# Projections of a one-core attention and expert layer: normalised rows transposed by DMA transfers from DRAM in place of TensorE

**Profiler page.** The page is one execution under the profiler, slowest core; times in us unless marked ns, Lnnn a source line. Parts: engine busy times, 40 slices in busy tenths (PEclk is TensorE's granted clock), DMA queues, the critical chain, the costliest instruction groups (busy, mean ns, idle before and its releaser), DMA issues. The chain is left out here.

```text
span 2169.7 us, 56004 instructions
## 1 busy us (share of the span) xinstructions
PE 1902.9 (88%) x20908; PEld 881.6 (41%) x20909; DVE 1651.9 (76%) x2078; ACT 1554.7 (72%) x3228; POOL 845.1 (39%) x1299
## 2 busy tenths in 40 slices
PE   5885599999999999999999999999999799999940
PEld 3553133333333333333333333333333588888840
DVE  6666989999899988898988989899894244434447
ACT  4663088888888888888888888888889555555520
POOL 4222032222423323333333243432423577777740
PEclk9998599999999999999999999999999899999975
DMA  5775202021220211303202033020200445555549
GB/s 170 238 237 138 35 7 39 7 39 19 33 45 8 46 28 26 51 8 46 36 18 45 6 53 52 9 46 5 46 17 7 145 142 161 176 154 179 153 154 351
DMA packets 126026, 172.31 MB, mean 79 GB/s; under 512 B 23653, under 2 KB 93806, under 8 KB 125808
## 3 DMA queue, kind: packets, MB, share of 16 engines
q1 hardware_dynamic: 99440, 125.13, 23.9%
q0 software_dynamic: 17920, 35.82, 5.6%
q10 hardware_dynamic: 8448, 8.39, 1.1%
HBM read 108.68 MB, written 62.14 MB: 79 GB/s over the span
## 5 line engine op out<-in xcount | busy, mean ns | idle before, releaser
L974 ACT ACTIVATE prob<-pS 128x512 f32<-128x512 f32 (+3 forms) x2560 | 1204.2, 535 | 204.8 <-PE pS L1031 170.0
L907 DVE TENSOR_REDUCE part_max<-pM 128x2 f32<-128x1024 f32 (+1 forms) x1024 | 1161.1, 1186 | 111.2 <-PE pM L1003 96.8
L1052 PE MATMUL pO<-prob,v_op 128*32 128x256 f32 (+1 forms) x9216 | 711.2, 380 | 27.0 <-ACT oT_sb L953 26.8
L1031 PE MATMUL pS<-q_op,k_op 50*128 50x512 f16 (+3 forms) x2560 | 523.3, 355 | 38.3 <-ACT prob L974 38.1
L1003 PE MATMUL pM<-k_op,q_op 48*128 48x512 f16 (+3 forms) x2560 | 482.8, 354 | 41.4 <-DVE part_max L907 27.8
L859 POOL TENSOR_SCALAR_AFFINE_SELECT prob<-prob 128x512 f32<-128x512 f32 x256 | 163.1, 637 | 577.0 <-ACT prob L974 575.9
L1031 PEld LDWEIGHTS pS<-q_op,k_op 50*128 50x128 f16 x2560 | 148.0, 93 | 539.4 <-ACT prob L974 485.6
L1052 PEld LDWEIGHTS pO<-prob,v_op 128*32 128x32 f32 x9216 | 183.5, 108 | 337.7 <-issue 169.2
L1531 PE MATMUL pGU<-xgT,v_low 128*128 128x256 f16 x1728 | 202.7, 274 | 2.6 <-ACT xgT L1442 2.4
L1531 PEld LDWEIGHTS pGU<-xgT,v_low 128*128 x1728 | 169.2, 98 | 32.6 <-issue 4.3
L825 POOL DMA_INDIRECT slot_d<-token_now,slot_now x128 | 131.7, 1029 | 114.3 <-POOL token_now L823 52.1
(11 more groups left out here) (167 smaller groups left out, 1411.6 us busy)
## 6 DMA issues: line engine op xcount, KB each, us to landing
split_d<-parts SPq DMA_DIRECT2D x64, 256.0 KB, 2.5
ys<-y_d SPq DMA_DIRECT2D x32, 512.0 KB, 10.8
q_op<-split_d SPq DMA_DIRECT2D x96, 128.0 KB
k_op<-split_d SPq DMA_DIRECT2D x96, 128.0 KB
x_sb<-in_L_attn_x SPq DMA_DIRECT2D x16, 512.0 KB, 5.3
stage<-in_L_ffn_gate_up_proj SPq DMA_DIRECT2D x32, 256.0 KB, 3.3
xn_d<-xn_parts SPq DMA_DIRECT2D x16, 512.0 KB, 6.0
o_d<-oT_sb SPq DMA_DIRECT2D x256, 32.0 KB
```

The source lines that it names most:

```text
L907: nc.vector.tensor_reduce(part_max[c % 2][:, :, pairs[0], qt % QT, slot], pM[bank][:, :, 0:w], AX.X, ALU.max).then_inc(bank_read[bank], 1)
L974: nc.scalar.activation(prob[s % RING][:, h, w0:CH], pS[score_bank(GH * s + h)][:, w0:CH], ACT.Exp, scale=kappa).then_inc(exp_done, 1)
L1031: nc.tensor.matmul(pS[score_bank(GH * s + h)][:, w0:CH], k_op[u][rows, i, kt * P:(kt + 1) * P], q_op[u][rows, i, c * CH + w0:(c + 1) * CH] ...
L1052: last = nc.tensor.matmul(pO[h * VW:(h + 1) * VW, w0:w1], v_op[u][:, kt, h, :], prob[s % RING][:, h, w0:w1], start=kt == 0 and x == 0, sto ...
```

**Old kernel.**

| | before |
|---|---|
| median time | 2174.44 us (2172.12 to 2175.36, 3 runs) |
| the profiled execution: its own time | 2171.69 us |
| the profiled execution: span | 2169.7 us |
| PE busy | 1902.9 us (88%) |
| DVE busy | 1651.9 us (76%) |
| ACT busy | 1554.7 us (72%) |
| POOL busy | 845.1 us (39%) |
| mean DMA rate over the span | 79 GB/s |

**Computes.**

```python
def reference(x, w_qkv, w_o, gate_w, gate_up_proj, down_proj):
    xn = layernorm(x, axis=-1)          # x: 4 x 2048 x 256, float32
    return x + attn(xn, w_qkv, w_o) + ffn(xn, gate_w, gate_up_proj, down_proj)

# attn: 16 heads of 16, causal softmax, output projection
# ffn: 8 experts, each token goes to its best 2, silu(gate) * up, then down
```

**Modification.** After the first block TensorE transposes nothing. SyncE's queue waits until both parts of a block are stored in DRAM and issues four transposing transfers, one for each part and half of the 256 columns, each 512 rows by 128 float16 values, straight into `xT`. They also wait until the V products of two blocks earlier have read the same `xT`. VectorE's norm and ScalarE's square root run two blocks ahead in place of one, and the loads of x four ahead. SyncE's program is unrolled over the 16 blocks. The first block is transposed as before.

```diff
--- before.py
+++ after.py
@@ -280,6 +280,8 @@
         stage_read = sem("stage_read")
         xT_done = sem("xT_done")
         xT_copied = sem("xT_copied")
+        xT_loaded = [sem(f"xT_loaded{u}") for u in range(2)]
+        COLUMNS = 16 * 2 * KC
         qk_done = sem("qk_done")
         hi_done = sem("hi_done")
         lo_done = sem("lo_done")
@@ -329,23 +331,51 @@
             for u in range(2):
                 load_chunk(sp, gate_up, down, 0, u, stage[u], stage_loaded[u])
 
-            def step(n, u, k):
-                if not (isinstance(n, int) and n >= NBLK - 2):
-                    sp.wait_ge(xn_done, n + 1)
-                    sp.dma_start(x_sb[u][:, :, :], x_t[bass.ds(n + 2, 1)].squeeze(0)).then_inc(x_loaded[u], 16)
+            def load_x(n, u):
+                sp.wait_ge(xn_done, n - 1)
+                sp.dma_start(x_sb[u][:, :, :], x_t[bass.ds(n, 1)].squeeze(0)).then_inc(x_loaded[u], 16)
+
+            def store_xn(n, u):
                 sp.wait_ge(xn_lo_done, n + 1)
                 sp.dma_start(xn_t[bass.ds(n, 1)].squeeze(0), xn_parts[u][:, :, :, :].rearrange("p j t d -> p j (t d)").bitcast(F32)
                              ).then_inc(xn_spilled[u], 16)
+
+            def load_columns(n, u, turn):
+
+                sp.wait_ge(xn_spilled[u], 16 * (turn + 1))
+                if not is_block(n, 1):
+                    sp.wait_ge(v_done, 4 * n - 4)
+                rows = xn_d[bass.ds(n * BLK, BLK), :].bitcast(F16)
+                for part in range(2):
+                    for c in range(KC):
+                        at = part * D + c * P
+                        sp.dma_start(xT[u][:, part, c, :], rows[:, at:at + P], transpose=True).then_inc(xT_loaded[u], 16)
+
+            def until(n, last):
+                return not (isinstance(n, int) and n > last)
+
+            for n in range(2):
+                load_x(n + 2, n)
+                store_xn(n, n)
+
+            def step(n, u, k):
+                if until(n, NBLK - 2):
+                    load_columns(n + 1, 1 - u, k + u)
                 for o in range(4):
                     side, half = o // 2, o % 2
+                    if o == 1 and until(n, NBLK - 5):
+                        load_x(n + 4, u)
+                    if o == 2 and until(n, NBLK - 3):
+                        store_xn(n + 2, u)
                     sp.wait_ge(lo_done, 4 * n + o + 1)
                     sp.dma_start(split_d[:, side, half * P:half * P + P, bass.ds(n * BLK, BLK)]
                                  .rearrange("t r c -> r t c"), parts[u][:, o, :, :]).then_inc(spilled[u], 16)
-                if not (isinstance(n, int) and n >= NBLK - 2):
+                if until(n, NBLK - 3):
                     sp.wait_ge(stage_read, n + 1)
                     load_chunk(sp, gate_up, down, k + 1, u, stage[u], stage_loaded[u])
 
-            every_block(sp, step)
+            for n in range(NBLK):
+                step(n, n % 2, n // 2)
             for u in range(2):
 
                 sp.wait_ge(xn_spilled[u], 16 * NBLK // 2)
@@ -467,10 +497,11 @@
                 last = nc.vector.scalar_tensor_tensor(w_vg[:, c, 1, D:], gT[:, c, :], w_scale[:, 3:4], w_vg[:, c, 0, D:],
                                                       ALU.mult, ALU.subtract)
             last.then_inc(w_ready, 1)
+            norm(1, 1, 0)
 
             def step(n, u, k):
-                if not is_block(n, NBLK - 1):
-                    norm(n + 1, 1 - u, k + u)
+                if not (isinstance(n, int) and n >= NBLK - 2):
+                    norm(n + 2, u, k + 1)
                 dve.wait_ge(stage_loaded[u], 32 * (k + 1))
                 for x, cols in enumerate((slice(0, 2 * FF), slice(2 * FF, 2 * FF + D))):
                     last = nc.vector.tensor_reduce(w_largest[:, x, bass.ds(n, 1)], stage[u][:, cols], AX.X, ALU.max,
@@ -489,15 +520,10 @@
                 act.wait_ge(veps_done, n + 1)
                 nc.scalar.activation(std[:, :], veps[:, :], ACT.Sqrt).then_inc(std_done, 1)
 
-            def xT_copy(n, u):
-                if not early(n):
-                    act.wait_ge(v_done, 4 * n - 4)
-                for part in range(2):
-                    act.wait_ge(xT_done, 2 * n + part + 1)
-                    nc.scalar.activation(xT[u][:, part, :, :], pT[:, part, :, :], ACT.Copy).then_inc(xT_copied, 1)
-
             root(0)
-            xT_copy(0, 0)
+            for part in range(2):
+                act.wait_ge(xT_done, part + 1)
+                nc.scalar.activation(xT[0][:, part, :, :], pT[:, part, :, :], ACT.Copy).then_inc(xT_copied, 1)
             act.wait_ge(scale_step, 3)
             for c in range(KC):
                 cols = w_raw[:, c, :].rearrange("p (h t d) -> p t h d", t=3, d=HD)
@@ -506,17 +532,16 @@
                 last = nc.scalar.activation(w_vg[:, c, 0, D:], gT[:, c, :], ACT.Copy, scale=w_scale[:, 3:4])
             last.then_inc(w_hi_ready, 1)
             act.wait_ge(scale_step, 4)
+            root(1)
 
             def step(n, u, k):
-                if not is_block(n, NBLK - 1):
-                    root(n + 1)
+                if not (isinstance(n, int) and n >= NBLK - 2):
+                    root(n + 2)
                 if not early(n):
                     act.wait_ge(spilled[u], SPILLS * k)
                 for o in range(4):
                     act.wait_ge(qk_done, 4 * n + o + 1)
                     nc.scalar.activation(parts[u][:, o, 0, :], pQK[o][:, :], ACT.Copy, scale=QK_SCALE).then_inc(hi_done, 1)
-                if not is_block(n, NBLK - 1):
-                    xT_copy(n + 1, 1 - u)
                 for j in range(JT):
                     act.wait_ge(v_done, 4 * n + j + 1)
                     nc.scalar.activation(v_all.tile(n * JT + j, n), pV[j % 2][:, 0:D], ACT.Copy, scale=vg_scale[:, 0:1])
@@ -534,28 +559,26 @@
                                            ident[0:EXPERTS, 0:EXPERTS])
             last.then_inc(gateT_done, 1)
 
-            def transposes(n, u):
-                for part, made in enumerate((xn_hi_done, xn_lo_done)):
-                    pe.wait_ge(made, n + 1)
-                    if not is_block(n, 0):
-                        pe.wait_ge(xT_copied, 2 * n + part - 1)
-                    for c in range(KC):
-                        for j in range(JT):
-                            last = nc.tensor.transpose(pT[:, part, c, j * P:(j + 1) * P],
-                                                       xn_parts[u][:, j, part, c * P:(c + 1) * P], ident_h[:, :])
-                    last.then_inc(xT_done, 1)
-
             pe.wait_ge(ident_h_ready, 1)
             pe.wait_ge(largest_done, 1)
             nc.tensor.transpose(pV[1][0:4, 0:P], largest[:, :], ident[:, :]).then_inc(largestT_done, 1)
             pe.wait_ge(power_step, 4)
             pe.wait_ge(ones4_set, 1)
             nc.tensor.matmul(pV[1][:, 0:4], ones4[:, :], power_diag[:, :], start=True, stop=True).then_inc(power_spread, 1)
-            transposes(0, 0)
+            for part, made in enumerate((xn_hi_done, xn_lo_done)):
+                pe.wait_ge(made, 1)
+                for c in range(KC):
+                    for j in range(JT):
+                        last = nc.tensor.transpose(pT[:, part, c, j * P:(j + 1) * P],
+                                                   xn_parts[0][:, j, part, c * P:(c + 1) * P], ident_h[:, :])
+                last.then_inc(xT_done, 1)
             pe.wait_ge(w_ready, 1)
 
             def step(n, u, k):
-                pe.wait_ge(xT_copied, 2 * n + 2)
+                if is_block(n, 0):
+                    pe.wait_ge(xT_copied, 2)
+                else:
+                    pe.wait_ge(xT_loaded[u], COLUMNS * (k + u))
                 for o in range(4):
                     side, half = o // 2, o % 2
                     if not is_block(n, 0):
@@ -566,8 +589,6 @@
                                                     start=c == 0 and (w, part) == PART_TERMS[0],
                                                     stop=c == KC - 1 and (w, part) == PART_TERMS[-1])
                     last.then_inc(qk_done, 1)
-                if not is_block(n, NBLK - 1):
-                    transposes(n + 1, 1 - u)
                 for j in range(JT):
                     if not (is_block(n, 0) and j < 2):
                         pe.wait_ge(v_copied, 4 * n + j - 1)
```

**Estimate beforehand.** The prediction took the projections' blocks to turn from TensorE-bound to DMA-bound: 14 blocks losing 1.8 us each (25 us) plus about 8 us at the start made +33 us, 2207 us, between 2160 and 2280; slower 0.72.

**Effect.** New time over old: 1.0143, so slower.

The changed kernel takes 2206.24 us (2203.86 to 2208.47, 7 runs) against 2175.05 us (2172.12 to 2177.08, 8 runs): 1.0143 times as long, 95% interval [1.0132, 1.0155], 31.2 us slower. The profiled execution took 2208.72 us, with a span of 2206.8 us.

What follows compares the result with a forecast made beforehand.

Steps and rivals of the forecast that it cites:

- 8 us at the start: Second block's start: a store landing after 6.2 us and four transfers put between low part and products, about 8 us later.
- the first term: Projections: 14 blocks lose 1.8 us each, 25 us in all.
- the price of a block, "12.4 us": Projections: a block of 512 tokens, 10.61 us before, estimated at 12.4 us, between 9.8 and 15.0 us.
- bound by DMA: Projections: the block turns from bound by TensorE to bound by DMA, at 12.4 us a block.
- The price by bytes: Transposing transfers of a block: 0.52 MB cost what their bytes cost, adding 1.7 us, block 9.8 us.
- the price by packets: Transposing transfers of a block: some 2,048 packets at 54 ns add 6.9 us, block 15.0 us, kernel 2243 us.
- a chain of store, wait and load longer than a block: Projections: risk that store, wait and load outlast a block, making the time more than 2243 us; no chance of its own.
- 2.44 us a block: TensorE in the projections: without two 0.62 us bursts and a 1.20 us wait, a block could shrink to about 8.2 us.

**Why the prediction came out right in its time and wrong in its mechanism.**

The forecast was 2207 us and slower; measured were 2206.24 us, 31.2 us slower. The sum agrees in its terms as well: 1.8 us for each of 14 blocks were forecast and 1.72 measured, 8 us at the start were forecast and 6.1 measured. The cause behind the first term was a wrong one.

**Main cause.** The transposing transfers are dear to issue, and they stand in a ring on the queue that also stores their source. Four issues of 1.26 us hold SyncE's queue for 5.04 us of a 12.30 us block, and all its issues together for 11.5 us. They start only when the store of their block has landed, 5.8 us after its issue in a block at 93.6 us, and the store of the next block is issued 1.7 us behind them; this ring closes the block at 12.3 us. Store, landing and transposes can't overlap, and meanwhile the other transfers stand behind the transposes: the DMA engines, 0.95 busy at 315 GB/s just before, were 0.66 busy at 174 GB/s during the issues. With plain copies of the same bytes in the same 256-byte runs the kernel took 2171.4 us, so transposing is worth 35 us. With transposes that read rows stored a block earlier (those of the block before), and the loads of x and of the expert weights on ScalarE's queue, it took 2175.4 us and a block 10.03 us, against 10.05 us with plain copies: transposing costs a block nothing once the ring is open and the queue has room. Both had to go: the older rows alone left 2190.3 us, the loads on the other queue alone 2197.9 us.

**What failed: the price of a block, "12.4 us", and "bound by DMA".** It was put midway between two prices for the added traffic: 9.8 us a block if the transfers cost what their bytes cost, 15.0 us if each short packet cost as much as a present one. The plain copies put an upper bound on that traffic: 10.05 us a block, with the queue's transfers at 96.3% of the engines. The price by bytes was nearly right, the price by packets far off, and a block would have become shorter than the 10.58 us before. The remaining 2.2 us of the 12.30 us are no traffic. That the blend came out at 12.4 us is a coincidence. Taking a tenth of the bytes away showed the same: 2205.0 us, where a kernel bound by DMA would have been near 2191.

**What was an aside and should have been the sum.** The prediction named a chain of store, wait and load longer than a block as a risk on top. That chain closes the block, at 12.3 us; the queue's own issues, which the prediction did not price at all, stand right under it at 11.5 us, 5.0 of them for the transposes. Both could have been laid out from the diff: the transfers wait for a store that is issued one step before, behind the previous transfers, and they are issued on the queue that carries all the rest. The landing had a row, 6.2 us; the time to issue a transposing transfer had none.

**The start.** A store and four transfers between the low part and the second block were put at 8 us. It took 6.1: the store was issued at 32.72 us, the transposes went at 35.65 us, and Q and K started at 42.45 us. The store landed in some 3 us here, with little else on the queue, and not in the 6.2 us of a full block.

**What TensorE gained.** The forecast saw 2.44 us a block to be had on TensorE (its two bursts of transposes and the wait between them), if DMA kept up. With blocks held by the ring nothing of it shows. Even with plain copies only 0.53 us a block came through, with the DMA engines 96.3% busy at 10.05 us and the queue still waiting for stores, and the start took back 3.5 us: 2171.4 us, 0.17% better than before.

**The rate of the transposing transfers.** Each issue of 1.26 us moves 131 KB, 104 GB/s from the one queue; a plain copy of the same bytes was issued in 0.51 us (median). The Trainium skill, page "Advanced Engine Details and Errata", section X-Bar Transpose (TRN2), has transposing transfers as fast as regular ones, with 350 to 400 GB/s expected. The issue does not agree with that, and there the measurement decides; no run here shows that rate for transposes. The blocks do agree, 10.03 us with transposes and 10.05 us with plain copies once the ring is open and the queue has room. All traffic together then went at 287 GB/s over 100 us.

**What is left open.** Why a transposing issue takes 1.26 us wasn't taken apart. A kernel that transposes its own rows with the ring open, the store further ahead of its load and the loads on two queues, wasn't tried; putting the store ahead by order alone gave 2207.6 us, because the queue then waited for GpSimd's low part (16.4 us on six stores).

**What to carry to other kernels.**

When data goes out to memory and back on one queue, draw the ring first: issue of the store, landing behind all that is queued ahead of it, issue of the load, and the next store behind that. Its length bounds the stage even when the engines have room (here they were 0.84 busy on average). Price a transfer twice, by what it takes of the DMA engines and by how long its issue holds the queue; the second was 1.26 us for a transposing transfer and about 0.5 us for a plain one of the same size. A remedy that lifts one of two close bounds shows a part of the gain at best: moving the other loads to a second queue brought 8.3 us, reading rows stored a block earlier 15.9 us, both together 30.8 us.

**What the runs showed of the hardware.**

- The issue of a transposing transfer of 512 rows by 128 float16 took 1.26 us at the median (1.12 to 1.93 us over 60 issues), and 1.27 us (1.13 to 2.29 us) with a second queue at work beside it and the DMA share at 1.06. A plain copy of the same bytes was issued in 0.51 us (0.37 to 1.30 us over 60 issues).
- Packets of 256 bytes were cheaper than feared: with 22,383 of 44,327 packets under 512 bytes, 291 GB/s went through in the run with plain copies.
- TensorE's granted clock was 1.00 in the kernel before, from the second block up to 185 us. In the changed kernel, with waits of 2 to 4 us ahead of Q and K, it was 0.50, its lower level of 1.2 GHz, at the start of a block's products in some of the blocks (106.0 to 107.5 us, for one), and 24 products took up to 7.04 us there in place of 5.35. It didn't set the block: two whose Q and K products ran at the full level (from 93.50 and 154.56 us) lasted 12.5 and 12.4 us, two that ran partly at the lower one (106.01 and 142.54 us) 12.3 and 12.0, and SyncE's queue waited for the Q and K parts only twice between 42 and 200 us, 3.0 us in all. Only the last block's 1.7 us went into the time.
